# Attribute matmuls of a message-passing kernel: 51 contraction rows made 128

### What is the reference?

```python
for l in range(num_layers):
    x_i = x[dst]
    x_j = x[src]
    m_in = jnp.concatenate([x_i, x_j, edge_attr], axis=1)   # 64 + 64 + 16
    m = jax.nn.relu(m_in @ msg_w[l] + msg_b[l])
    agg = jax.ops.segment_sum(m, dst, num_segments=n)
    u_in = jnp.concatenate([x, agg], axis=1)
    x = jax.nn.relu(u_in @ upd_w[l] + upd_b[l])
```

### Which lines change?

The edge buffer and the weight and mask buffers get 128 rows in place of 64. The buffer's rows from 48 on keep the ones that GpSimd writes at the start (now into all rows; the transfers of attributes then overwrite rows 0 to 47), and rows 51 to 127 of the weights are zeros. The three attribute matmuls of a tile contract over all 128 rows. The stationary operand is the edge buffer, the moving one the weights.

```diff
 KE = 3 * DE + 3
-WR = 64
+WR = PART
...
-            nc.gpsimd.memset(edge_f[32:WR, :, :, :], 1.0).then_inc(s_iota, 1)
+            nc.gpsimd.memset(edge_f[:, :, :, :], 1.0).then_inc(s_iota, 1)
...
                                 for s in range(3):
-                                    nc.tensor.matmul(o, edge_f[0:KE, b, h * H + t, :], w_e3[0:KE, s, :],
+                                    nc.tensor.matmul(o, edge_f[:, b, h * H + t, :], w_e3[:, s, :],
                                                      start=(s == 0), stop=False)
```

### What does the profiler show before the change?

The page is one execution under the profiler, slowest core; times in us unless marked ns, Lnnn a source line. Parts: engine busy times, 40 slices in busy tenths (PEclk is TensorE's granted clock), DMA queues, the critical chain, the costliest instruction groups (busy, mean ns, idle before and its releaser), DMA issues.

```text
span 8947.6 us, 305648 instructions
## 1 busy us (share of the span) xinstructions
PE 6879.1 (77%) x103650; PEld 5759.0 (64%) x103650; DVE 6392.2 (71%) x24634; ACT 3132.1 (35%) x7461; POOL 6426.9 (72%) x6813
## 2 busy tenths in 40 slices
PE   3555555554688888888888888888888988888887
PEld 2444444443577777777767777777766777777775
DVE  7777787777766676667666666666666666666776
ACT  3444444444233333333343333333333333333333
POOL 5777777775477777777667777777756777777773
PEclk8666666666676666666676666666676566666676
DMA  4222222221111111111111111111111111111111
GB/s 70 44 42 44 43 44 43 43 44 34 49 36 36 36 36 36 36 36 36 31 42 36 36 36 36 36 36 36 36 32 40 36 36 36 36 36 36 36 37 45
DMA packets 423383, 349.00 MB, mean 39 GB/s; under 512 B 243053, under 2 KB 301325, under 8 KB 423055
## 3 DMA queue, kind: packets, MB, share of 16 engines
q0 software_dynamic: 212992, 220.23, 12.5%
q1 hardware_dynamic: 210319, 127.86, 5.6%
HBM read 307.59 MB, written 40.00 MB: 39 GB/s over the span
## 4 chain that ended last, share of the span: by engine, by line
PE 37%; POOL 24%; issue 16%; DVE 13%; ACT 3%; DMA 3%; DVEq 3%; ACTq 1%; POOLq 0%; SPq 0%
POOL rows_raw L455 24%; PE ps L916 13%; PE ps L875 9%; PE ps L912 8%; PE ps L891 5%; ACT hot_t L677 3%; DVE ps L1318 2%; DMA rows_raw<-x_ext,idx 2%; DVE shared L1271 2%; DVE agg_raw L1282 2%; DVE shared L1270 2%; DVEq L1356 1%; PE ps L827 1%; DVE shared L1018 1%; PE ps L813 1%
## 5 line engine op out<-in xcount | busy, mean ns | idle before, releaser
L455 POOL DMA_INDIRECT rows_raw<-q_table,idx x4992 | 4746.7, 951 | 1550.1 <-issue 1503.9
L1282 DVE TENSOR_TENSOR agg_raw<-agg_raw,ps 128x128 f32 x4992 | 1403.5, 281 | 1506.9 <-PE ps L875 967.3
L916 PE MATMUL ps<-shared,hot_t 128*128 128x64 bf16 x29952 | 2300.8, 228 | 0.0
L912 PE MATMUL ps<-w_e,edge_f 51*128 51x64 bf16 x14976 | 1570.0, 223 | 809.5 <-ACT hot_t L677 802.2
L455 POOL DMA_INDIRECT rows_raw<-x_ext,idx x1664 | 1592.2, 957 | 585.0 <-issue 580.5
L875 PE MATMUL ps<-shared 128*128 128x64 bf16 x29952 | 1887.8, 230 | 15.2 <-DVE agg_raw L1282 14.1
L916 PEld LDWEIGHTS ps<-shared,hot_t 128*128 128x128 bf16 x29952 | 1567.9, 118 | 388.1
L875 PEld LDWEIGHTS ps<-shared 128*128 128x128 bf16 x29952 | 1709.9, 125 | 18.0 <-DVE agg_raw L1282 17.6
L677 ACT COPY hot_t<-ps 128x512 bf16<-128x512 bf16 x2496 | 1398.2, 590 | 870.3 <-PE ps L891 867.7
L912 PEld LDWEIGHTS ps<-w_e,edge_f 51*128 51x128 bf16 x14976 | 846.1, 108 | 1247.7 <-ACT hot_t L677 884.3
L1271 DVE TENSOR_SCALAR shared<-iota,relc 128x256 bf16<-128x256 bf16 x5016 | 1475.1, 294 | 0.0
(11 more groups left out here) (167 smaller groups left out, 4957.9 us busy)
## 6 DMA issues: line engine op xcount, KB each, us to landing
rows_raw<-q_table,idx POOLq DMA_INDIRECT x4992
edge_f<-e_parts SPq DMA_DIRECT2D x312, 192.0 KB
rows_raw<-x_ext,idx POOLq DMA_INDIRECT x1664
e_parts<-x_t_raw SPq DMA_DIRECT2D x104, 192.0 KB, 2.1
x_t_raw<-in_edge_t SPq DMA_DIRECT2D x104, 128.0 KB
q_table<-shared SPq DMA_DIRECT2D x75, 128.0 KB, 2.0
idx<-in_src_cols SPq DMA_DIRECT2D x416, 8.0 KB
x_ext<-xs_t SPq DMA_DIRECT2D x2, 1617.0 KB, 20.6
```

What stands on the lines that cost most here:

```text
L455: nc.gpsimd.indirect_dma_start(dest[:, b, t, :], None, table, IndirectOffsetOnAxis(ap=idx[:, b, t:t + 1], axis=0)).then_inc(s, 16)
L912: nc.tensor.matmul(o, edge_f[0:KE, b, h * H + t, :], w_e3[0:KE, s, :], start=(s == 0), stop=False)
L916: last = nc.tensor.matmul(o, hot_t[:, p % 2, tt, j * PART:(j + 1) * PART], win[:, H * (q % 2) + t, j * PW + s * D:j * PW + (s + 1) * D], s ...
L1282: v.tensor_tensor(a, a, agg_slot(tau)[:, :, 0:D], ALU.add).then_inc(s_acc, 1)
```

### How fast was the old version?

| what | value |
|---|---|
| time, median of 3 runs | 8942.25 us (8930.66 to 8953.43) |
| the profiled execution's own time | 8949.43 us |
| its span | 8947.6 us |
| TensorE matmul (PE) busy | 6879.1 us (77%) |
| TensorE weight load (PEld) busy | 5759.0 us (64%) |
| VectorE (DVE) busy | 6392.2 us (71%) |
| GpSimd (POOL) busy | 6426.9 us (72%) |
| ScalarE (ACT) busy | 3132.1 us (35%) |
| mean granted TensorE clock | 0.655 |

### Did it help?

The kernel needs nearly the same time, 0.19% less.

| | before | changed |
|---|---|---|
| time, median of 20 runs | 8942.15 us | 8926.88 us |
| span of the profiled execution | 8947.6 us | 8922.7 us |
| TensorE matmul busy | 6879.1 us | 5202.7 us |
| idle ahead of the attribute matmuls | 809.5 us | 2416.5 us |
| mean granted TensorE clock | 0.655 | 0.776 |

The ratio is 0.9981, 95% interval 0.9974 to 0.9988. The kernel is faster by about 15 us, while TensorE is busy for 6879.1 - 5202.7 = 1676 us less. The 20 runs of the kernel before took 8928.90 to 8972.14 us, those of the changed one 8918.75 to 8935.91 us.

The account below looks back on a forecast made before the run. GpSimd's gathers were taken to bound the edge stages, so TensorE's saving would mostly become idle time. Only an estimated 8 us would reach the end: 8942 - 8 = 8934 us, range 8910 to 8962 us.

Parts of the forecast that it names:

- The gathers set the pace: Edge stages: GpSimd's gathers, 1.26 us per tile, fill 6297 us over three layers whatever TensorE does; 474 of 479 gaps issue.
- about 320 us less TensorE time: Attribute matmuls in the edge stages: 0.021 us saved on each of 14976, some 0.5 us per part of 8 tiles.
- with slack behind it: TensorE's waits between gathered parts: 1.45 us idle at each part's first attribute matmul, 809.5 us in all, counted as slack.
- the term of 8 us: Whole kernel: saving reaching the end, from part of the non-issue gaps plus a little work after each layer's last gather.
- part of 46.2 us of gaps that were not put down to issue: GpSimd's gather gaps: 1550.1 - 1503.9 = 46.2 us not issue; part of it was to be saved.
- a little behind the last gather of each layer: Work after each layer's last gather: a little saved there, unsized alone, within the 8 us together.
- The risk that a fuller array lowers the clock: TensorE in edge stages: lower granted clock, 11.4 against 10.1 us per part, some 800 us, 9750 us; given little chance.

### Why was the prediction right in the whole and wrong in three of its steps?

The main cause of the measured outcome: in the edge stages of the three layers the eight gathers of a part of 8 tiles take 10.03 us, GpSimd makes them back to back before and after the change, and the other engines' loop needed 9.6 us on the average for the same part already with 51 rows. Of the 1676 us taken off TensorE, 1607 us therefore came back as idle time ahead of its attribute matmuls (809.5 to 2416.5 us). With half of the gathers left out the same change took 873 us off the kernel (8659.74 us, the median of four runs, to 7786.80 us in one run); with all of them it took 15 us.

**The gathers set the pace.** The prediction read this from gaps that were nearly all issue, and it holds: the gathers' busy time and gaps were 4746.7 + 1550.1 us before and 4743.6 + 1548.9 us after. TensorE had the highest busy share, 77% against GpSimd's 72%. The Trainium skill, "Perfetto Trace Analysis", section "Identifying the Most-Contended Engine", warns that the matmul busy share is no good measure of how close a kernel is to the roofline. The traces agree: TensorE formed the same products in 6879.1 us of busy time before and in 5202.7 us after. It was the gaps between the gathers of the three layers that told the limit: 0.30 us each and, but for one wait for the indices at the start of each layer, never longer.

**What the matmuls save: the term "about 320 us less TensorE time" was mis-sized, 1676 us were measured.** The prediction compared a 51-row matmul with its 128-row neighbours, 0.093 against 0.072 us, as if the neighbours were undisturbed, and left the clock as it was. The neighbours were disturbed: the six matmuls behind the attributes took 0.43 us where another attribute group followed and 0.31 us where transposes over 128 rows did. A passage between the two kinds costs 0.11 to 0.12 us at the low clock of 1.2 GHz (0.43 - 0.32 going in, 0.28 - 0.16 coming out) and 0.10 to 0.11 us at the high one of 2.4 GHz (0.19 - 0.09 coming out, 0.28 - 0.17 going in), two of them for each of 4992 tiles, so an estimate of 1000 to 1150 us. The rest goes with the clock, whose mean rose from 0.655 to 0.776; no run separates the two. Halving the passages at 51 rows, by putting the attribute matmuls of two tiles side by side, took 1103 us off the busy time, again with a higher clock, 0.758. With 64 rows the groups took as long as with 51, and with 65 as long as with 128. By the Trainium skill, "TensorEngine Tiling (Array Packing)", section "Key Properties", a change of the tiling mode, not just of the tile, drains the engine. Its section "Available Configurations" lists modes with tiles of 32, 64 and 128 rows. The step between 64 and 65 rows in these traces (0.27 against 0.16 us for three matmuls) agrees; that the passage is such a drain is not shown.

**The failed step: TensorE's 1.45 us of idle time in each part taken as room ("with slack behind it").** That idle time was mostly the latency of the loop: VectorE's addition, ScalarE's ReLU and copy, then the matmul. With half the gathers left out, 677.5 of the 809.5 us of it in the whole span were still there, and a part shrank by 0.4 us only, not by 1.4. The two limits, 9.6 and 10.03 us, were nearly level. The forecast survived because the gathers' was the longer one, and that it was longer than the loop's by so little the prediction had not seen.

**What reaches the end: the term of 8 us was mis-sized, 15 us were measured.** The prediction took part of 46.2 us of gaps that were not put down to issue, and a little behind the last gather of each layer. The first part gave next to nothing: 17.1 us of it were 56 gaps of 0.3 us, as long as any issue gap, and 29.1 us were waits for the indices at the start of a layer, 28.5 us after; all gaps together fell by 1.2 us. The second part gave nearly all of it. A part of the old loop that ran at the low clock throughout took 10.4 us, more than its gathers, and the loop left a backlog, so the last rows of the second layer were added 18.3 us after their gather began, against 4.7 us. Over three layers the time from the start of the last gather to the start of the last accumulation fell by 23.4 us of the 24.9 us between the two profiled spans; that the medians lie only 15 us apart fits a backlog that is not there in every execution (with 64 rows, where the matmul groups took as long as with 51, the one trace had 15.4 to 15.7 us in place of 20.3 to 29.3 us). The change made in the last of 52 loop steps of each layer alone gave a ratio of 0.9982 (0.9973 to 0.9991), where the full change gave 0.9981. That the forecast of 8934 us lay only 7 us from 8926.88 us is in part luck, since a share of its term was put on gaps that gave 1.2 us.

**The risk that a fuller array lowers the clock** did not come: the granted clock rose, in the layers from about 0.65 to about 0.81. With the same 128-row matmuls but half the gathers left out it was 0.91 from 2900 to 3900 us.

### What carries over to other kernels?

Before taking time off an engine, ask which engine has gaps that never vary, and measure by leaving its work out how far below it the others run; here 10.03 against 9.6 us, so that 1676 us of TensorE time bought 15 us, half of the gathers left out bought 3% by itself, and only both together 13%. Read the cost of a matmul over fewer rows at its neighbours too, since half of it stood in their rows here. When a queue that feeds the others runs without a pause, what is left to win lies before its first item and after its last, and a change of the last loop step alone tells how much lies behind.

### What did the runs show of the hardware?

- Matmuls over 51 or 64 rows among matmuls over 128 cost 0.11 to 0.12 us at each passage at the low clock and 0.10 to 0.11 us at the high one. With 65 rows no such cost showed (0.16 and 0.32 us for the two groups, as with 128), and 51-row matmuls in a row ran at 53 ns each at the low clock, as 128-row ones did.
- Less work on TensorE went with a higher granted clock: with 128 rows it was busy for 609 us of the 1000 us from 2900 on, at a clock of 0.82, against 878 us at 0.64 before. In the changed kernel the groups right behind the idle 4.1 us of a part went at 0.16 and 0.32 us, the low level of 1.2 GHz, and later in the part at 0.09 and 0.17 us, the high one of 2.4 GHz.
- An indirect gather of 128 rows kept GpSimd busy for 0.95 us and was followed by a gap of 0.30 us, over the 4992 gathers of the layers, with TensorE busy for 6879.1 us or for 5202.7 us.
